# Layer pipeline of a fused token, mixer and expert kernel: a new order of the first steps and of each step's blocks

### What does this kernel compute?

```python
h = s4d_kernel(log_dt, x, B, inv_A_real, A_imag, 1024)   # (16, 128, 1024)
h = concat([h, txt], axis=1)                             # (16, 256, 1024)
h = h + attn(layernorm(h))
h = h + experts(layernorm(h))

def attn(x):
    h = x @ Win.T + bin                       # width 128
    for l in range(4):
        y = silu(layernorm(h) * l1w + l1b)
        y = causal_conv(y, p ** t)            # one complex decay per channel, plus a last_conv term
        h = h + y * sc_lin
        y = layernorm(h) * l2w + l2b
        h = h + silu(y @ W1.T + b1) @ W2.T + b2      # 128 -> 512 -> 128
    return layernorm(h) @ Wout.T + bout

def experts(x):                               # 8 experts of rank 16, the best 2 by gate, softmax
    return x @ base_w.T + base_b + 2 * sum_e(w_e * (x @ A_e.T) @ B_e.T)
```

### What was edited?

In step 0 ScalarE makes the mixer's `y` ahead of the two copies of the late rows, and TensorE runs the late projection in two parts with the mixer's transposes between them. The rotations from 32 to 64 of layers 1 to 3 (and of layer 1 to 128) go to GpSimd; VectorE's last doublings of layers 1, 2, 3 stand in steps 0, 2, 4 and no longer in 1, 2, 4. The centering of the third weight block moves to step 1. In odd steps the mixer's ("gate's") transposes stand behind one block of the FFN's hidden layer, where they stood behind two. In even steps ScalarE makes `y` ahead of most of the weight splitting, and `HIGHS` has a place more. The groups of 2, 3 and 4 fillers become single fillers at two places of a step.

```diff
--- before.py
+++ after.py
@@ -913,7 +913,9 @@
         m_done = sem(ctx, "m_done")
         s_made = sem(ctx, "s_made")
         load_in = [sem(ctx, f"load_in{r}") for r in range(LOAD_RING)]
+        rot_steps = sem(ctx, "rot_steps")
         rot_dve_steps = sem(ctx, "rot_dve_steps")
+        late_rotations = sem(ctx, "late_rotations")
         eps_made = sem(ctx, "eps_made")
         hi_made = sem(ctx, "hi_made")
         lo_made = sem(ctx, "lo_made")
@@ -983,15 +985,15 @@
         PIECES = LOADS * SPLITS
 
 
-        HIGHS = {0: (0, 0, 3), 1: (0, 1, 2), 2: (1, 1, 0), 3: (1, 1, 2), 4: (2, 1, 0), 5: (1, 1, 2), 6: (2, 1, 0), 7: (1, 1, 0)}
+        HIGHS = {0: (0, 0, 0, 3), 1: (0, 0, 1, 2), 2: (0, 1, 1, 0), 3: (2, 0, 1, 1), 4: (1, 1, 1, 0), 5: (2, 0, 1, 0), 6: (1, 1, 1, 0),
+                 7: (2, 0, 1, 0)}
         POOL_LOWS = {1: (0, 1, 2), 2: (3, 4, 5), 3: (6, 7, 8), 4: (9, 10, 11), 5: (12, 13, 14, 15), 6: (16, 17, 18),
                      7: (19, 20, 21), 8: (23,)}
         DVE_LOWS = {7: 22}
         assert sum(sum(k) for k in HIGHS.values()) == PIECES
         assert sorted([n for k in POOL_LOWS.values() for n in k] + list(DVE_LOWS.values())) == list(range(PIECES))
 
-        ROTATIONS = {0: [(l, SEQ // 8, SEQ // 4) for l in range(EARLY_LAYERS, DEPTH)],
-                     1: [(1, SEQ // 4, SEQ)], 2: [(2, SEQ // 4, SEQ)], 4: [(3, SEQ // 4, SEQ)]}
+        ROTATIONS = {0: 1, 2: 2, 4: 3}
 
         def pool_lows(n):
 
@@ -1087,6 +1089,14 @@
                     biased_row(TILES - 1)
 
             pool.memset(eps_part[:], (EPS / DIM) ** 0.5).then_inc(eps_made, 1)
+            count = [0]
+
+            def step(*several):
+                for ins in several:
+                    count[0] += 1
+                    ins.then_inc(rot_steps, 1)
+                pool.wait_ge(rot_steps, count[0])
+
             for i in range(UNITS):
                 one, two = halves(i)
                 if first_leads(i):
@@ -1096,7 +1106,10 @@
                 if not first_leads(i):
                     row_rstd(0, one)
                 if i == 0:
+                    double(pool, step, rot, rotation_products, slice(EARLY_LAYERS, DEPTH), SEQ // 8, SEQ // 4)
                     late_row_rstd()
+                    double(pool, step, rot, rotation_products, slice(EARLY_LAYERS, EARLY_LAYERS + 1), SEQ // 4, SEQ // 2)
+                    pool.sem_inc(late_rotations, 1)
                 for n in POOL_LOWS.get(i, ()):
                     split_low(n)
                 if i >= UNITS - HALVES:
@@ -1312,10 +1325,11 @@
                 for part, conv in enumerate((conv_re[:], conv_im[:])):
                     dve.wait_ge(gain_made, 2 * one + part + 1)
                     dve.tensor_tensor(conv, gain[:, part], rot[:, part, l], ALU.mult).then_inc(conv_made, 1)
-                for layer, have, want in ROTATIONS.get(i, []):
-                    double_one(dve, step, rot, late_pair, layer, have, want)
                 if i == 0:
                     split_bias()
+                if i in ROTATIONS:
+                    dve.wait_ge(late_rotations, 1)
+                    double_one(dve, step, rot, late_pair, ROTATIONS[i], SEQ // (4 if i else 2), SEQ)
                 if i == 3:
                     bias_level()
                 if i in DVE_LOWS:
@@ -1436,46 +1450,53 @@
             act.wait_ge(eps_made, 1)
             for i in range(UNITS):
                 one, two = halves(i)
-                opening, between, closing = HIGHS[i]
+                l = one // BATCH
+                opening, late, between, closing = HIGHS[i]
+
+                def first_silu():
+                    act.wait_ge(turned[0], one + 1)
+                    if one > 0:
+                        act.wait_ge(turned_y_made, one)
+                    act.activation(y, t_ps(0, one), ACT.Silu, bias=vec[:, l, LN1_B:LN1_B + 1],
+                                   scale=vec[:, l, LN1_W:LN1_W + 1]).then_inc(y_made, 1)
+
                 if first_leads(i):
                     variance(0, one)
-                if two is not None:
+                    for _ in range(opening):
+                        next_high()
+                    if two is not None:
+                        variance(1, two)
+                    if i == 2:
+                        move_weights(4)
+                    first_silu()
+                    if i == 0:
+                        for h in range(HALVES):
+                            act.wait_ge(late_counted, h + 1)
+                            act.activation(row[:, TILE_OF[LATE_TOKENS], half(h)], late_rows_ps[h], ACT.Copy).then_inc(late_rows_moved, 1)
+                        for k in range(2):
+                            move_weights(k)
+                    for _ in range(late):
+                        next_high()
+                    if two is not None:
+                        scaled_second(two)
+                        for _ in range(between):
+                            next_high()
+                        hidden_silu(two)
+                else:
                     variance(1, two)
-                if i == 1:
-                    move_weights(3)
-                if not first_leads(i):
+                    if i == 1:
+                        move_weights(2)
                     for _ in range(opening):
                         next_high()
                     variance(0, one)
-                if i == 0:
-                    for h in range(HALVES):
-                        act.wait_ge(late_counted, h + 1)
-                        act.activation(row[:, TILE_OF[LATE_TOKENS], half(h)], late_rows_ps[h], ACT.Copy).then_inc(late_rows_moved, 1)
-                if i == 2:
-                    move_weights(4)
-                if first_leads(i):
-                    for _ in range(opening):
-                        next_high()
-                else:
+                    if i == 1:
+                        move_weights(3)
                     scaled_second(two)
                     for _ in range(between):
                         next_high()
                     hidden_silu(two, [0])
-                l = one // BATCH
-                act.wait_ge(turned[0], one + 1)
-                if one > 0:
-                    act.wait_ge(turned_y_made, one)
-                act.activation(y, t_ps(0, one), ACT.Silu, bias=vec[:, l, LN1_B:LN1_B + 1],
-                               scale=vec[:, l, LN1_W:LN1_W + 1]).then_inc(y_made, 1)
-                if first_leads(i) and two is not None:
-                    scaled_second(two)
-                    for _ in range(between):
-                        next_high()
-                if i == 0:
-                    for k in range(3):
-                        move_weights(k)
-                if two is not None:
-                    hidden_silu(two, range(0 if first_leads(i) else 1, FC))
+                    first_silu()
+                    hidden_silu(two, range(1, FC))
                 for _ in range(closing):
                     next_high()
 
@@ -1574,11 +1595,12 @@
                         mm = pe.transpose(late_rows_ps[h][:, c * P:(c + 1) * P], late_kT[:, h * per + c], ident[:])
                     mm.then_inc(late_rows_turned, 1)
 
-            def late_project():
-
-                for c in range(KC):
+            def late_project(chunks):
+
+                for c in chunks:
                     mm = pe.matmul(late_proj_ps, late_kT[:, c], winc[:, c], start=(c == 0), stop=(c == KC - 1))
-                mm.then_inc(late_projected, 1)
+                if chunks[-1] == KC - 1:
+                    mm.then_inc(late_projected, 1)
 
             def wide(dst, x_hi_c, x_lo_c, at, start, stop, hs=range(HALVES), x_lo_at=None):
 
@@ -1682,41 +1704,44 @@
                 if i == 0:
                     first_of(0)
                     late_turn()
-                    late_project()
-                if i == 1:
-                    center_weights(3)
-                    pe.wait_ge(weights_made, 3)
-                    keep_clock(3, 6)
-                if i == 2:
-                    keep_clock(2, 6)
-                    center_weights(4)
-                if first_leads(i):
-                    if i > 2:
-                        keep_clock(4, 6)
+                    late_project(range(KC // 2))
                     turn_normal(0, one)
-                    if two is not None:
-                        turn_normal(1, two)
-                        bias_of_back(two)
-                        if i == 2:
-                            pe.wait_ge(weights_made, 3 + i)
-                        hidden(two)
+                    late_project(range(KC // 2, KC))
+                    for k in range(2):
+                        center_weights(k)
+                    pe.wait_ge(late_items_made, 1)
+                    first_of(1)
+                    center_mix(one)
+                elif first_leads(i):
+                    if i == 2:
+                        center_weights(4)
+                    else:
+                        keep_clock(1, 6)
```

(28 more changed lines are left out.)

### What does the profiler show before the change?

How to read it: one execution, slowest core, us unless ns; L and a number is a source line. 1 busy time by engine, 2 the same in 40 slices (tenths; PEclk the granted TensorE clock), 3 DMA queues, 4 the chain that set the end, 5 groups by cost and what they waited for, 6 DMA issues and landing times.

```text
span 213.9 us, 3410 instructions; the slowest of 8 cores (211.9 to 213.9 us)
## 1 busy us (share of the span) xinstructions
PE 176.8 (83%) x1108; PEld 155.2 (73%) x1108; DVE 139.9 (65%) x340; ACT 118.3 (55%) x303; POOL 119.4 (56%) x181
## 2 busy tenths in 40 slices
PE   0044699989995886978888788899999999999993
PEld 0044499888995884957777677798788888888882
DVE  0899999898985696884893544577645724824502
ACT  2999886979754584877878777644330030012000
POOL 3875999999987128175567888462291500410400
PEclk9999559999999997999999999999999999999998
DMA  4796000000000691059512000000002002001102
GB/s 87 162 332 224 2 2 3 0 0 3 0 0 0 168 297 44 3 141 340 160 32 108 2 0 5 0 0 2 3 0 98 0 0 101 0 0 60 41 0 100
DMA packets 4386, 13.46 MB, mean 63 GB/s; under 512 B 912, under 2 KB 1296, under 8 KB 4112
## 3 DMA queue, kind: packets, MB, share of 16 engines
q1 hardware_dynamic: 4368, 13.24, 19.9%
HBM read 11.14 MB, written 2.10 MB: 62 GB/s over the span
## 4 chain that ended last, share of the span: by engine, by line
PE 41%; POOL 9%; issue 7%; DVE 6%; ACT 3%; POOLq 0%; DVEq 0%; ACTq 0%
PE banks L1590 26%; POOL wf L1052 5%; PE banks L1547 3%; PE banks L1509 3%; POOL l_rstd L1047 3%; PE banks L1633 2%; PE banks L1617 2%; PE banks L1525 1%; ACT squares L1354 1%; POOL row L1060 1%; DVE banks L1306 1%; PE banks L1631 1%; DVE xn L1131 1%; DVE banks L1301 1%; ACT y2l L1381 1%
## 5 line engine op out<-in xcount | busy, mean ns | idle before, releaser
L1590 PE MATMUL banks<-wf,x_hi 128*128 128x512 f32 x128 | 36.4, 400 | 0.0
L740 PE MATMUL k_ps<-xs,ys 128*128 128x128 f32 (+1 forms) x256 | 32.6, 290 | 2.3 <-POOL ys L386 1.4
L740 PEld LDWEIGHTS k_ps<-xs,ys 128*128 128x128 f32 x256 | 31.9, 206 | 3.1 <-issue 3.0
L1077 POOL TENSOR_TENSOR row<-row,kT 128x1024 f32<-128x1024 f32 x4 | 9.6, 2408 | 37.7 <-DVE conv_im L1199 37.7
L1590 PEld LDWEIGHTS banks<-wf,x_hi 128*128 128x128 f32 x128 | 23.3, 189 | 5.1
L1047 POOL TENSOR_TENSOR l_rstd<-var,minus_half 128x2 f32<-128x2 f32 x18 | 13.2, 733 | 23.2 <-ACT squares L1354 23.0
L1052 POOL TENSOR_TENSOR wf<-wf_raw,wf 128x472 fp32r<-128x472 f32 x18 | 20.9, 1193 | 0.0
L1590 PE MATMUL banks<-wf,x_lo 128*128 128x512 f32 x64 | 20.8, 396 | 0.0
L1547 PE MATMUL banks<-y2l,w 128*128 128x256 f32 x64 | 17.9, 416 | 3.3 <-ACT y2l L1381 2.6
L386 POOL TENSOR_TENSOR ys<-w_im,n 128x512 f32<-128x512 f32 x16 | 17.0, 1067 | 0.7 <-PE k_ps L740 0.2
L1354 ACT ACTIVATE squares<-banks,eps_part 128x128 f32<-128x128 f32 x36 | 12.9, 363 | 7.7 <-PE banks L1509 7.3
(11 more groups left out here) (226 smaller groups left out, 420.0 us busy)
## 6 DMA issues: line engine op xcount, KB each, us to landing
wf_raw<-in_experts SPq DMA_DIRECT2D x6, 708.0 KB, 8.0
out<-row SPq DMA_DIRECT2D x8, 256.0 KB, 2.0
w_raw<-in_experts SPq DMA_DIRECT2D x2, 708.0 KB, 5.3
row<-in_txt SPq DMA_DIRECT2D x2, 512.0 KB, 7.2
w<-in_w_t SPq DMA_DIRECT2D x1, 1024.0 KB, 9.7
w_raw<-in_w_n SPq DMA_DIRECT2D x1, 1024.0 KB, 12.0
kT<-in_row_bias SPq DMA_DIRECT2D x2, 512.0 KB, 10.1
win_sb<-in_win_n SPq DMA_DIRECT2D x1, 512.0 KB, 5.4
```

The source lines that it names most:

```text
L740: mm = pe.matmul(to, y[:, r, part, h:h + 2].rearrange("p h b c -> p (h b c)"), x[:, r, h:h + heads].rearrange("p h b a -> p (h b a)"), sta ...
L1590: mm = pe.matmul(dst[:, half(h)], x, w, start=(start and k == 0), stop=(stop and k == 2))
```

### How fast was the old version?

| | us |
|---|---|
| median of 3 runs | 215.62 (215.57 to 215.76) |
| the profiled execution, its time | 215.64 |
| its span on the slowest core (core 7) | 213.9, granted clock 0.965 |
| core 1, next slowest | 213.7, granted clock 0.965 |
| core 0, the highest clock | 212.4, granted clock 0.999 |
| cores 2 to 6 | 211.9 to 213.1, granted clock 0.973 to 0.984 |

### Faster or slower?

The kernel now needs 1.1% less time.

| | before | after |
|---|---|---|
| median, us | 215.59 (214.38 to 215.76) | 212.94 (212.58 to 213.46) |
| the profiled execution, its time | 215.64 | 213.06 |
| its span on the slowest core | 213.9 (core 7) | 211.3 (core 4) |
| all cores | 211.9 to 213.9 | 208.6 to 211.3 |

The ratio is 0.9891, interval 0.9849 to 0.9933: 1.1% or 2.65 us faster, where 213.2 us were forecast.

The account below looks back on a forecast made before the run. Until about 137 us the prediction took the chain between the engines, not one engine, as the bound. Its terms, 1.75 + 0.2 + 0.5 = 2.4 us, taken from 215.6 gave 213.2 us, range 212.2 to 214.6.

Parts of the forecast that it names:

- Step 0: Start of the layers: copies leave the chain, two of three rotations leave VectorE in effect; y2 1.75 us earlier.
- Odd steps: Mixer's transposes earlier, about 0.15 us a step; less a second ScalarE split, 0.2 us for steps 3, 5, 7 together.
- Even steps give nothing: In the layers' even steps no gain was claimed, because y2's chain bounds them.
- The clock: TensorE in step 1: its wait shrinks from 1.56 to about half a microsecond; half of a 1.1 us cost counted, 0.5 us.
- thinned fillers: Strongest way to slower: granted clock falls in three more stretches, 1.1 us each, giving 217.0 us; slower had chance 0.05.
- the gain arrive nearly whole: Behind the layers, after about 137 us: TensorE almost gapless, so the layers' saving reaches the end nearly whole.

### Why the total was right and several steps of it were not

**The main cause.** The kernel went from 215.59 to 212.94 us because the pipeline of the layers is 3.45 us shorter wherever TensorE has its full clock (67.95 to 64.5 us from the layers' start to the first output multiplication). Which part gives how much was shown by putting back one part of the changed kernel at a time: with the two row copies of step 0 ahead of `y` again it lost 0.97 us, with the rotations on VectorE again 1.18 us, with the mixer's transposes behind two hidden blocks again 1.05 us. These make 3.2 of the 3.45 us, but they don't add up place by place: behind step 1 they give 0.90 us where 0.54 was gained, and behind step 2 nothing where 0.26 was gained. ScalarE's new order in the even steps touches both places and wasn't put back alone. Some 0.9 us of the gain doesn't reach the slowest core, by a costlier fall of its clock and a later end of the output part.

**Step 0: right, with two small misses that nearly cancel.** The prediction took the copies out of the chain and two of three rotations off VectorE. It had xn of step 1 (the normalised rows, on VectorE) 2.2 us earlier and y2 (the input of the FFN's hidden layer, on ScalarE) 1.75 earlier. Measured from the layers' start, xn came 1.9 us earlier and y2 1.88. The difference at xn is ScalarE: three weight splits of 1.56 us in all end 0.4 us behind the product (`center_mix` on TensorE) that the next variance waits for. The moved weight copies, which the prediction let delay y2 by some 0.4 us, delayed nothing: y2 starts 0.96 us behind xn, and before it was 0.95. That is also why putting the copies back cost 0.97 us, though `y` came 1.32 us later. Each of VectorE's three rotations of before took 0.9 us and not 0.8 (77.69 to 80.34 for the three).

**Odd steps: right mechanism, size almost four times too small.** The prediction gave 0.15 us a step for the earlier transposes, subtracted something for a second split on ScalarE and kept 0.2 us for steps 3, 5 and 7 together. It was 0.27, 0.27 and 0.22 us there, and the same 0.27 in step 1, which the sum left out: 1.03 us. The estimate looked at the wait printed beside `y`, 0.17 us. That is not what the wait costs, since two ScalarE instructions that are both ready overlap: in the changed kernel `s` starts at 96.49 and takes 0.47 us, but `y` starts at 96.86, 0.37 behind it, where before it started 0.65 behind it (100.39 and 101.04). The second opening split on ScalarE delayed nothing: with the transposes alone behind two blocks again, steps 3 and 5 are back at the 8.84 us of before.

**Step 2: missed.** "Even steps give nothing" holds for steps 4 and 6 (6.17 and 6.12 us before and after). But the doubling of layer 1 was in step 1 and ended just ahead of both xn of step 2; with the rotations put back on VectorE, that interval grew by 0.62 us. The prediction saw this work leave step 0 and did not follow the part that left step 1. Between y2 of steps 1 and 3 the change gained 0.54 + 0.26 = 0.80 us. The transposes put back alone gave back 0.27 of it and the rotations 0.62, both ahead of step 2; the 0.26 behind step 2 came back in neither. Both runs kept ScalarE's new order of step 2, in which the mixer's `y` comes ahead of a weight split and y2 behind it: with the rotations back y2 stands 0.95 us behind `y`, before it was 0.45. The traces so point to this order for the shift from one interval to the other; it was not shown by a run of its own.

**The clock: cause right, credit wrong.** The prediction laid the fall in step 1 to TensorE's wait of 1.56 us. That is so: with nine fillers instead of three in that wait, in the kernel before, no core of 8 fell in the profiled execution (3 of 8 before), and the time over four executions was 0.9954 of before (0.9936 to 0.9972). It then counted half of 1.1 us as a gain, as if step 1 were the only place. In step 1, where the wait is now 0.78 us, no core falls any more, but the change also took three of four fillers from the place ahead of the transposes of steps 4 and 6. TensorE now has two waits there, 0.72 and 0.75 us, where it had one, 0.86 us in step 4 and 1.02 us in step 6. In the changed kernel one core of 8, and in a second run three of 8, fell in one of these steps and lost some 1.65 us, more than the 0.95 to 1.15 of before. The slowest core is such a core both times, so the term was -0.5 us and not +0.5. With the fillers in their old groups in steps 2, 4 and 6 and none in steps 3, 5 and 7 no core of 8 fell, and the slowest span was 210.0 us instead of 211.3 and 211.0. By their spans and clocks, none of 16 further cores of that kernel fell either. Which of these places matters was not separated. The prediction had named thinned fillers as the way to a slower kernel; it was the right place with too large a price, since each core fell at most once.

The Trainium skill, TensorE: Matmul & The Clock Gate, section Part 1: The HAM clock gate, says that the monitor behind the gate runs free of the kernel's start, so that the same kernel meets it at different phases. The traces agree: cores 0 and 4 of the changed kernel have the same waits in step 6 (0.72, 0.75 and 0.20 us), and only core 4 fell.

**Behind the layers: not foreseen.** The prediction let the gain arrive nearly whole. The slowest core needs some 0.4 us more from the first output multiplication to the end. 0.25 of it is a wait on VectorE between the maximum over the experts' gate and the instruction behind it, in the first slot of the output part, in all 8 cores. It is gone where the rotations are back on VectorE, and there in each kernel that leaves them on GpSimd; what ties it to the place in VectorE's instruction stream stands in the last section. The rest, 0.17 us, lies in the last 12 us and is within what cores of one run differ by there.

**Sum.** Forecast: 1.75 + 0.2 + 0.5 = 2.45 us. Measured on the slowest cores of the two profiles: 3.45 - 0.5 - 0.4 = 2.55, and 0.06 of an earlier start, 2.6 us. The total was near by luck: two losses that were not seen stand against a gain of the layers that was taken too small by 1.5 us.

### What carries over to other kernels?

Work that is moved leaves two places: follow it out of each step where it was, not only out of the one on which the change is centred, and price a printed wait by the starts of the instructions around it, as two ready instructions overlap. On 8 cores the slowest decides, so a fall of the clock that meets one core in eight is paid in full; fillers belong into the wait that is left, up to the instruction that ends it. Here the changed kernel with its fillers in groups has a slowest span 1.0 to 1.3 us below that with single ones. The steps of such a pipeline mostly repeat within a few hundredths of a us from core to core, so a table of their lengths settles what the times of a run can't.

### What did the runs show of the hardware?

- The granted clock of TensorE fell to its lower level behind quite short waits: 1.56 us in step 1 before, and 0.72, 0.75 and 0.20 us with little work between them in step 6 after. With the same program and the same waits some cores fell and others kept the upper level. Over four profiles with lone fillers in steps 2 to 7, 17 of 32 cores fell once (1, 3, 6 and 7 of 8; of the two cores that could be read in a fifth, none did), and each lost 1.6 to 1.7 us; with the groups of fillers, on the same chip as those with 6 and 7, none of 8 did. The sum of the waits does not decide it: step 6 of the kernel before has 0.46, 1.02 and 0.42 us, with eight filler instructions ahead of the 1.02, and fell there in none of the 16 cores of two profiles.
- A wait of 0.25 us on VectorE between two instructions of the gate stands in the same place in all cores of the changed kernel and of the three experiments that keep its VectorE program, and in none of the kernel before or of the two experiments whose VectorE program has 16 instructions more. The traces' DMA records tie it to the place in VectorE's stream. In all 64 cores of the eight profiles a transfer of 8 KB of the kind "instruction" starts 0.65 to 0.96 us behind the 316th record of VectorE (semaphore instructions counted). In the kernels with the wait that record is the very instruction that waited; with 16 instructions more ahead of it, it is a semaphore instruction some 6 us earlier. No run moved the place by itself. The Trainium skill, Runtime: NRT & Kernel Launch, section Instruction fetch mechanics, says that an engine's instruction memory is refilled in fixed blocks while it runs. The traces agree as far as these transfers go; that the wait comes from the end of such a block is likely and not shown.
